# New orders on TensorE, VectorE and ScalarE, and the corner sums of gathered tiles on GpSimd

### What is the reference?

```python
def _dcn(h, woff, boff, w2, b2):
    off = conv3x3(h, woff) + boff
    o, mask = off[:, :18].reshape(B, 9, 2, H, W), sigmoid(off[:, 18:])
    y, x = o[:, :, 0] + base_y, o[:, :, 1] + base_x
    samp = _bilinear(h, y, x) * mask[:, None]     # 4 corners, each weighed by its nearness
    return einsum("bckhw,ock->bohw", samp, w2) + b2
h = relu(bn1(conv1x1(x, w1)))
h = relu(bn2(_dcn(h)))
x = relu(bn3(conv1x1(h, w3)) + x)                 # end of layer 1
q, k, v = wq @ x + bq, wk @ x + bk, wv @ x + bv   # layer 2
x = gamma * (softmax(q @ k) @ v) + x
```

### Which lines change?

Three things are changed.

GpSimd adds the corners. VectorE keeps the multiplication of a gathered tile, GpSimd does the two additions for tile t-1 after it has issued the gathers of tile t. VectorE's next multiplication waits for the sums, since the buffer is shared.

The orders of TensorE, ScalarE and VectorE in layer 1 are written anew. In the start of layer 1 the second half of the table is turned before the offsets, the first product runs all its chunks with the table's first part and then all with the second, and the first one-hot rows are made before the second part's other half and the mask. In the middle the spreads and the convolutions stand between the two halves of a product, and the turns of gathered tiles move.

In layer 2 the projections of groups 1 and 2 stand close together, ahead of the cross scores, and the second has its values in another bank.

```diff
         def v2_bank(g):
-            return (c1, a1, a1)[g]
+            return (c1, a1, d0)[g]
...
+            def add_corners(t):
+                pool.wait_ge(corners_weighed, t + 1)
+                pool.drain()
+                nc.gpsimd.tensor_tensor(weighed[:, :, 0:2 * R], weighed[:, :, 0:2 * R], weighed[:, :, 2 * R:4 * R], ALU.add)
+                pool.drain()
+                if t >= 2:
+                    pool.wait_ge(st_mm, t - 1)
+                nc.gpsimd.tensor_tensor(samples[:, t % 2, :].rearrange("p (k r) -> p k r", r=R), weighed[:, :, 0:R],
+                                        weighed[:, :, R:2 * R], ALU.add).then_inc(sample_ready, 1)
+                pool.drain()
...
                         bass.IndirectOffsetOnAxis(ap=rows_all[:, at:at + 1], axis=0)).then_inc(got_in, 16)
+                if t:
+                    add_corners(t - 1)
+            add_corners(TILES - 1)
...
+            def l1_first_product():
+                pe.wait_ge(part_one, SIDES)
+                for part in range(PARTS16):
+                    if part:
+                        pe.wait_ge(part_two, SIDES)
+                    for k in range(TCHUNKS):
+                        if part == 0:
+                            pe.wait_ge(hot_ready, k + 1)
+                        last = nc.tensor.matmul(hot_bank(0), table16[:, k, part, :], hots(0)[:, k, :],
...
@@ TensorE, layer 2: the waits
-                if g:
-                    pe.wait_ge(q2_ready, g)
-                    pe.wait_ge(k2_ready, g)
-                    pe.wait_ge(k2_copied, g)
-                    pe.wait_ge(v2_ready, g)
+                if g == 2:
+                    pe.wait_ge(weigh_done, PRODUCTS + 1)
...
-                if s > EARLY:
+                if s == EARLY:
+                    pe.wait_ge(v2_ready, 3)
+                else:
                     pe.wait_ge(queries_max, s - EARLY)
...
@@ TensorE, the order
             l1_offsets()
+            l1_table(1)
             l1_offsets_turn()
-            l1_table(1)
...
-            l1_product(1)
+            l1_product(1, 0, 6)
+            l1_corners_turn(0)
+            l1_product(1, 6)
             l1_asked(3)
-            l1_corners_turn(0)
             l1_spread(0)
...
-            l1_turn(2)
-            l1_product(5, 0, 4)
-            l1_conv(4)
-            l1_turn(3)
-            l1_product(5, 4, 6)
-            l1_spread(5)
-            l1_product(5, 6)
+            l1_product(5, 0, 4)
+            l1_conv(4)
+            l1_spread(5)
+            l1_turn(2)
+            l1_turn(3)
+            l1_asked(8)
+            l1_asked(9)
+            l1_product(5, 4)
...
-            l1_turn(4)
             l1_product(7, 0, 4)
             l1_conv(6)
-            l1_product(7, 4, 6)
             l1_spread(7)
-            l1_product(7, 6)
+            l1_turn(4)
             l2_project(0)
-            l1_turn(5)
+            l1_product(7, 4)
             l1_product(8, 0, 4)
             l1_conv(7)
+            l1_spread(8)
+            l1_turn(5)
...
             l1_conv3(2)
+            l2_project(1)
             l2_values_early(1)
-            l2_project(1)
+            l2_project(2)
             l2_cross_keys(4)
...
             l2_cross_queries(4)
-            l2_project(2)
...
@@ VectorE, the corner weights and the sums
-                dve.wait_ge(mask_exp, 1)
                 nc.vector.scalar_tensor_tensor(frac[:, :, :], offs[:, :, 0:YX], 0.5, low[:, :, :], ALU.add, ALU.subtract)\
                     .then_inc(frac_ready, 1)
+
+            def l1_mask():
+                dve.wait_ge(mask_exp, 1)
...
                 dve.wait_ge(got_in, 16 * DMA_TAPS * (t + 1))
+                if t:
+                    dve.wait_ge(sample_ready, t)
...
-                dve.drain()
-                nc.vector.tensor_tensor(weighed[:, :, 0:2 * R], weighed[:, :, 0:2 * R], weighed[:, :, 2 * R:4 * R], ALU.add)
-                dve.drain()
-                if t >= 2:
-                    dve.wait_ge(st_mm, t - 1)
-                nc.vector.tensor_tensor(samples[:, t % 2, :].rearrange("p (k r) -> p k r", r=R), weighed[:, :, 0:R],
-                                        weighed[:, :, R:2 * R], ALU.add).then_inc(sample_ready, 1)
-                dve.drain()
...
@@ VectorE, the order
+            l1_hot(0)
             l1_part_two(1)
-            l1_hot(0)
+            l1_mask()
             l1_corners()
             l1_corner_parts()
             l1_hot(1)
             l1_x1(0)
+            l1_hot(2, 0, 4)
             l1_weigh(0)
-            l1_hot(2)
+            l1_hot(2, 4)
             l1_x1(1)
+            l3_weights()
             l1_weigh(1)
-            l3_weights()
+            l1_hot(3)
             l1_samples(0)
-            l1_hot(3)
             l1_weigh(2)
+            l1_hot(4)
             l1_samples(1)
-            l1_hot(4)
             l1_weigh(3)
+            l1_hot(5)
             l1_samples(2)
-            l1_hot(5)
             l1_weigh(4)
+            l1_hot(6)
             l1_samples(3)
-            l1_hot(6)
             l1_weigh(5)
...
             l1_hot(8)
+            l1_weigh(7)
             l2_project(0)
-            l1_weigh(7)
             l1_samples(5)
```

More of the change, by code:

```diff
@@ L257, in build @@
         off4_mm, off4_copied, off_mm = sem("off4_mm"), sem("off4_copied"), sem("off_mm")
-        off_read, mask_exp, rows_ready = sem("off_read"), sem("mask_exp"), sem("rows_ready")
+        mask_exp, rows_ready, corners_weighed = sem("mask_exp"), sem("rows_ready"), sem("corners_weighed")
         got_in = sem("got_in")
@@ L708, in l1_corners_turn @@
                 last.then_inc(cw_mm, 1)
+            def l1_first_product():
[7 more added lines that the diff above has]
+                        last = nc.tensor.matmul(hot_bank(0), table16[:, k, part, :], hots(0)[:, k, :],
+                                                start=k == 0 and part == 0, stop=k == TCHUNKS - 1 and part == PARTS16 - 1)
+                last.then_inc(hot_mm, 1)
             def l1_product(i, first=0, end=TCHUNKS, piece=None):
                 if first == 0:
[L713 to L716, removed]
+                    if piece == 1:
                         pe.wait_ge(weigh_done, i)
@@ L1039, in _ @@
             l1_x1(0)
-            l1_product(0)
+            l1_first_product()
             l1_asked(2)
             l1_x1(1)
-            l1_product(1)
+            l1_product(1, 0, 6)
+            l1_corners_turn(0)
+            l1_product(1, 6)
             l1_asked(3)
-            l1_corners_turn(0)
             l1_spread(0)
-            l1_asked(4)
-            l3_weights()
[L1049 to L1053, removed]
+            l3_weights()
+            l1_spread(1)
+            l1_product(2, 0, 4)
+            l1_conv(0)
+            l1_spread(2)
+            l1_asked(4)
+            l1_product(2, 4)
+            l1_product(3, 0, 4)
             l1_conv(1)
-            l1_product(2, 6)
+            l1_conv(2)
+            l1_spread(3)
             l1_asked(5)
@@ L1058, in _ @@
             l1_turn(0)
[L1059 to L1063, removed]
+            l1_product(3, 4)
+            l1_product(4, 0, 4)
+            l1_conv(3)
+            l1_spread(4)
             l1_asked(6)
@@ L1066, in _ @@
             l1_turn(1)
[L1067 to L1071, removed]
+            l1_product(4, 4)
+            l1_product(5, 0, 4)
[3 more added lines that the diff above has]
+            l1_turn(3)
             l1_asked(8)
             l1_asked(9)
-            l1_turn(2)
-            l1_product(5, 0, 4)
-            l1_conv(4)
-            l1_turn(3)
-            l1_product(5, 4, 6)
-            l1_spread(5)
-            l1_product(5, 6)
+            l1_product(5, 4)
             l1_conv_dma(0)
@@ L1083, in _ @@
             l1_conv(5)
+            l1_spread(6)
             l1_conv3(0)
-            l1_product(6, 4, 6)
-            l1_spread(6)
-            l1_product(6, 6)
-            l1_turn(4)
+            l1_product(6, 4)
             l1_product(7, 0, 4)
             l1_conv(6)
-            l1_product(7, 4, 6)
             l1_spread(7)
-            l1_product(7, 6)
+            l1_turn(4)
             l2_project(0)
-            l1_turn(5)
+            l1_product(7, 4)
             l1_product(8, 0, 4)
             l1_conv(7)
+            l1_spread(8)
+            l1_turn(5)
             l2_scores(0)
             l2_scores(1)
-            l1_product(8, 4, 6)
-            l1_spread(8)
-            l1_product(8, 6)
+            l1_product(8, 4)
             l2_scores(2)
@@ L1106, in _ @@
             l1_conv(8)
-            l1_product(9, 4, 6, 0)
             l1_spread(9)
             l1_turn(6)
-            l1_product(9, 6, TCHUNKS, 0)
             l2_shift_early()
+            l1_product(9, 4, TCHUNKS, 0)
             l1_product(9, 0, TCHUNKS, 1)
-            l1_turn(7)
             l2_shifted_early(0)
             l2_shifted_early(1)
+            l1_turn(7)
+            l2_shifted_early(2)
             l1_conv_dma(1)
             l1_conv(9, 0)
```

(28 more changed lines are left out.)

### What did one profiled run look like?

How to read it: one execution, slowest core, us unless ns; L and a number is a source line. 1 busy time by engine, 2 the same in 40 slices (tenths; PEclk the granted TensorE clock), 3 DMA queues, 4 the chain that set the end, 5 groups by cost and what they waited for, 6 DMA issues and landing times.

```text
span 191.7 us, 2555 instructions; the slowest of 8 cores (185.4 to 191.7 us)
## 1 busy us (share of the span) xinstructions
PE 167.8 (88%) x915; PEld 101.9 (53%) x915; DVE 108.7 (57%) x272; ACT 80.3 (42%) x158; POOL 43.2 (23%) x54
## 2 busy tenths in 40 slices
PE   6999999997498799999685797896997999799994
PEld 1575653564453323443133234566964998378993
DVE  0757873352695759999464627423583017856531
ACT  2833557363512222344206011474405666666550
POOL 2034000200545755665570000006000003000000
PEclk9999999999999789999999579998599999999999
DMA  4330000001012111110110000000000000000001
GB/s 119 103 138 0 0 3 0 2 0 58 24 33 55 41 29 44 41 43 27 55 41 14 0 3 0 0 0 0 3 0 0 0 3 2 0 0 0 3 0 55
DMA packets 2332, 4.51 MB, mean 24 GB/s; under 512 B 656, under 2 KB 1296, under 8 KB 2320
## 3 DMA queue, kind: packets, MB, share of 16 engines
q0 software_dynamic: 1024, 2.10, 3.9%
q1 hardware_dynamic: 1008, 1.73, 2.9%
q10 hardware_dynamic: 288, 0.52, 0.8%
HBM read 3.82 MB, written 0.52 MB: 23 GB/s over the span
## 4 chain that ended last, share of the span: by engine, by line
PE 72%; DVE 10%; ACT 7%; issue 5%; DVEq 2%; DMA 2%; ACTq 0%
PE pd L725 18%; PE pd L966 4%; PE pq L588 3%; PE pa L747 3%; PE pc L602 2%; DMA x<-x_dram 2%; PE pd L602 2%; PE pq L823 2%; PE pq L953 2%; PE pa L534 2%; PE pq L873 2%; PE pa L873 2%; PE pq L541 2%; ACT cells L1244 2%; PE pc L737 2%
## 5 line engine op out<-in xcount | busy, mean ns | idle before, releaser
L502 POOL DMA_INDIRECT got<-cell_table,rows_all x32 | 31.6, 988 | 30.4 <-DMA got<-cell_table,rows_all 12.4
L725 PE MATMUL pd<-hot_late,table 128*128 128x512 f16 (+1 forms) x112 | 25.7, 368 | 0.0
L1184 ACT ACTIVATE corner_rows<-pc 128x512 f32<-128x512 f32 x10 | 6.0, 597 | 34.6 <-PE pc L737 31.0
L725 PE MATMUL pd<-expT,table 128*128 128x512 f16 x64 | 16.7, 409 | 3.9 <-DVE expT L1617 3.9
L725 PEld LDWEIGHTS pd<-hot_late,table 128*128 128x128 f16 x112 | 10.4, 102 | 11.7 <-issue 4.3
L1617 DVE TENSOR_SCALAR hot_late<-asked,wts 128x512 f16<-128x512 f16 x48 | 14.4, 371 | 0.6 <-issue 0.3
L725 PEld LDWEIGHTS pd<-expT,table 128*128 128x128 f16 x64 | 6.1, 103 | 12.3 <-issue 5.2
L1651 DVE TENSOR_TENSOR hot_weighed<-pd,corner_rows 128x512 f32<-128x512 f32 (+1 forms) x11 | 7.0, 639 | 9.8 <-ACT corner_rows L1184 5.7
L1225 ACT ACTIVATE expT<-pq 128x512 f32<-128x512 f32 x16 | 8.8, 599 | 5.3 <-PE pq L588 5.1
L1617 DVE TENSOR_SCALAR expT<-asked,wts 128x512 f16<-128x512 f16 x32 | 9.7, 376 | 0.1
L509 POOL TENSOR_SCALAR base<-x,gbv 128x512 f32<-128x512 f32 x2 | 3.1, 1564 | 28.7 <-ACT x L1304 28.7
(11 more groups left out here) (328 smaller groups left out, 356.3 us busy)
## 6 DMA issues: line engine op xcount, KB each, us to landing
wts<-weights_dram SPq DMA_DIRECT2D x1, 1006.0 KB, 5.6
x<-x_dram ACTq DMA_DIRECT2D x2, 256.0 KB, 4.7
got<-cell_table,rows_all POOLq DMA_INDIRECT x32
cell_table<-tabS SPq DMA_DIRECT2D x1, 256.0 KB, 2.4
out_dram<-got SPq DMA_DIRECT2D x1, 128.0 KB, 1.8
out_dram<-got SPq DMA_DIRECT2D x2, 64.0 KB, 1.5
wts<-weights_dram SPq DMA_DIRECT2D x1, 96.5 KB, 5.0
wts<-weights_dram SPq DMA_DIRECT2D x1, 71.5 KB, 3.9
```

The costliest lines, as they stand in the source:

```text
L502: nc.gpsimd.indirect_dma_start(got[:, t, k, :], None, table, bass.IndirectOffsetOnAxis(ap=rows_all[:, at:at + 1], axis=0)).then_inc(got_in ...
L725: last = nc.tensor.matmul(to, table16[:, k, part, :], hots(i)[:, k, own], start=k == 0 and part == 0, stop=k == TCHUNKS - 1 and part == PA ...
L1184: return nc.scalar.activation(to, bank, ACT.Copy)
```

### What were the times without the change?

| | |
|---|---|
| three runs | 192.97, 193.87, 216.8 us; median 193.87 |
| profiled execution | 193.55 us; its slowest core's span 191.7 us |
| spans of the eight cores | 185.4 to 191.7 us |
| PE busy | 167.8 us, 88% |
| DVE busy | 108.7 us, 57% |
| ACT busy | 80.3 us, 42% |
| POOL busy | 43.2 us, 23% |
| PE, 79 to 94 us | 15.00 of 15 us, granted clock 1.00 |
| PE, 62 to 68 us | 4.37 of 6 us, granted clock 0.74 |
| PE, 104 to 112 us | 5.22 of 8 us, granted clock 0.61 |
| PE, 132 to 146 us | 12.16 of 14 us, granted clock 0.76 |

### Did it help?

The kernel now needs 4.7% more time.

The kernel after takes 203.66 us (median of four runs, 201.89 to 206.73) against 194.41 us: a ratio of 1.0471, with a 95% interval of 1.0332 to 1.0611. It is slower by 9 us. Some executions of every kernel fall into a second state with a lower clock and a longer time, so from here on kernels are compared by the medians of their undisturbed executions: 202.8 us for the kernel after, and for the kernel before 193.2 us over all sessions (eleven executions, 190.1 to 195.0 us; 191.4 us in the two beside the first three experiments, 193.5 us in the six beside the last two). The profiled execution took 201.89 us, its slowest core's span is 200.1 us, where it was 191.7 us.

What follows compares the result with a forecast made beforehand. TensorE was taken as the bound, through its products and waits that lower its clock. Gains of 10.9 us less losses of 7.3 us left 3.6 us gained: 190.3 us predicted, between 184.5 and 195.5 us.

Steps and rivals of the forecast that it cites:

- The gains: Layer 1's start, the turns of tiles 4 and 5, and layer 2's projections: together 10.9 us saved.
- the earlier start of layer 1: In layer 1, the third product starts 1.7 us earlier and part of its low clock goes: 2.5 us saved together.
- shorter turns: TensorE's turns of tiles 4 and 5 wait 2 us instead of 5.9: 3.9 us saved, plus 2 us of low clock.
- the two projections side by side: In layer 2, a 1.6 us wait goes and perhaps as much low clock: 2.5 us saved together.
- A sum takes about 1.6 us: On GpSimd, a gathered tile's two additions take 0.9 and 0.46 us, about 1.6 us with drains.
- The step that failed: On GpSimd, tile 3's sum stands behind tile 4's gathers and is ready near 89 us, ahead of product 5's second half.
- The start of the third group: On GpSimd, the third group of gathers must wait for the first sum, until near 70 us.
- 5 us of stall: Loss on TensorE, which turns tile 3 ahead of product 5's second half: 5 us of waiting past the savings.
- 1.5 us of clock: Loss on TensorE counted with the stall: 1.5 us for lowered clock.
- 0.8 us for tile 6: Loss from the slower sum of tile 6 on GpSimd: 0.8 us.
- The way to the other side: GpSimd's adds take twice the estimate, late groups delay the next: near 198 us; chance of slower by over 2%: 0.13.

Runs made afterwards that it cites:

- the first three experiments: Whole change with VectorE adding, 183.9 us; kernel before with only the additions on GpSimd, 213.3 us; whole change without the drain before the first addition, 197.4 to 202.4 us.
- the last two: New orders with VectorE adding plus unread additions on GpSimd, 191.0 us; whole change with GpSimd adding only tiles 4 to 7, 190.9 us.

### Why was the prediction wrong?

The main cause of the slowdown is that the two additions of each gathered tile were given to GpSimd, between its groups of gathers. The new orders with the sums left on VectorE took 183.9 us, 7.5 to 9.3 us less than the kernel before (191.4 us beside them, 193.2 us over all sessions); the sums moved to GpSimd in the old orders took 213.3 us, 20 to 22 us more; both together take 202.8 us. The forecast was 190.3 us, in a range that ended at 195.5.

- *The gains: 10.9 us from the earlier start of layer 1, shorter turns and the two projections side by side.* With the sums put back on VectorE the kernel gained 7.5 to 9.3 us: most of it, but less than forecast. The third product started at 61.4 us there, before at 64.7, and its eight matmuls took 1.9 us in place of 3.5. The turns of tiles 4 and 5 waited 1.3 us, where 2 were forecast to be left of 5.9; but that of tile 3 waited 1.7 us where it had not waited before, so all turns together still waited 4.6 us of the 7.0. The wait of 1.6 us between the projections was gone.
- *A sum takes about 1.6 us on GpSimd with its drains.* This was mis-sized. The additions themselves measured 0.77 and 0.50 us, less than estimated; VectorE took 0.43 and 0.29. The section "Engine selection" of the page "GPSIMD Engine Reference" of the Trainium skill says that an addition of two tiles is about twice as slow on GpSimd; the trace agrees, with 1.7 to 1.8. But with the drain ahead of it a sum ended 3.1 to 3.5 us after the last gather. So the slower adder costs 0.55 us a tile (1.27 us for the pair against 0.72), and the drain ahead of it 1.8.
- *The step that failed: the sum of tile 3 is ready near 89 us, since it stands behind the gathers of tile 4.* The queue was seen, its length was not. The start of the third group was put near 70 us and measured at 71.05 us: GpSimd waited 7.1 us for VectorE's first product, as foreseen. From there the 89 us come out if a round of gathers still takes the 6.6 us that it had before, as if a sum fitted into the 1.8 us in which a group lands. It doesn't: a drain ahead of the addition lasts until 1.8 to 1.9 us after the last gather's end, about as long as the landing had taken; only then come the additions, and then 0.77 us in place of 0.3 ahead of the next gather. The two rounds that follow took 9.3 and 8.9 us. So tile 3's sum came at 97.0 us: 1 us for the later start, 5 us for the two longer rounds and 1.8 us for the drain ahead of the addition make up the 8 us. TensorE stood 8.2 us before its turn. Of the 20 us from 80 to 100 us it was busy 9.1, VectorE 4.0 and ScalarE 2.2, and the granted clock was 0.68 on average; with VectorE adding TensorE was busy 18.4 at 0.91.
- *5 us of stall, 1.5 us of clock and 0.8 us for tile 6: 7.3 us.* The cost was 18.9 us. The turns waited 20.5 us, where they waited 4.6 us with VectorE adding in the same orders. Tiles 1 and 2 alone cost 5.9 us of waiting (3.1 and 2.8) and weren't in the sum at all: with VectorE adding TensorE turned tiles 0 to 2 at 70.0, 75.0 and 79.6 us, and rounds of 8.9 us cannot keep up with that. Tiles 5 and 6 waited 2.6 us each.
- *The way to the other side: 198 us if the additions took twice their estimate and every late group delayed the next, with tile 3 then 5 us later and tiles 5 and 6 stalled again.* It came out on that side and further, and much as told: a sum with its drain took about twice the 1.6 us, the groups delayed each other, tile 3 was 8 us later, and tiles 5 and 6 stalled. Only the reason differs: it was the drain, and not the additions, that took longer than estimated. All of slower by over 2% had been given a chance of 0.13.

Two shares of the 18.9 us can be told apart. With VectorE adding, and GpSimd making the same additions for nobody, the kernel took 191.0 us: 7.1 us is what the additions cost by their time on GpSimd, nearly all of it by delaying the gathers. The other 11.8 us come from handing over: the third group waits for VectorE's product of the first tile (it started 20.9 us after the first group, where it was 15.8 us with the additions made for nobody), each sum waits behind the next tile's four gathers (tile 2's product was ready at 80.4 us, its sum at 88.5), and VectorE's next product waits for the sum, 5.7 us in all. It also feeds on itself: VectorE, held up by TensorE, had no product of tile 4 ready, and GpSimd stood still for another 6.5 us ahead of that sum. How the 11.8 us divide among these wasn't tried. With the sums of the last four tiles on GpSimd and the first four on VectorE the kernel took 190.9 us, so about 11.9 us come only with the first four tiles, among them tile 3, which TensorE turns right after tile 2. These shares are differences of medians from three sessions, in which the kernel before took 191.4 to 193.9 us, so they are good to a us or two.

Why a drain lasts as long as it does is not shown outright. That it ends about when the group has landed rests on two likenesses: of lengths (1.7 to 1.9 us after the last gather, against 1.7 to 1.8 us of waiting for the landing in the kernel before), and of times (with the additions made for nobody, VectorE's product, released by the landing, started twice and GpSimd's addition 0.3 us later each time). With the drain ahead of the first addition left out, the one ahead of the second ended at the same distance from the last gather.

### What carries over to other kernels?

An engine that is busy 23% of the time is no spare adder if it is the one that issues transfers in rounds: count the new length of its round, with every drain, and hold it against the pace at which the results are consumed. Here, with VectorE adding, TensorE turned eight tiles from 70.0 to 114.9 us, one every 6.4 us on average and the first three 4.8 us apart. Rounds of 6.6 us could feed that, since they had a head start; rounds of 8.9 us could not. Work that is handed to another engine takes its place in that engine's order, so ask what stands in front of it and who waits behind, and time the two halves of a mixed change apart: here a gain of 7.5 to 9.3 us was hidden under a loss of about 20.

### What was not expected of the hardware?

- Ahead of an addition on GpSimd a drain behind indirect gathers took 1.8 us (1.81 to 1.90 us in three rounds), though the addition touched nothing of theirs. Without it the addition started 0.02 us after the gather's end (70.84 to 70.86 us).
- The first gather after additions and their drain started 0.77 us after the last of them, a gather after a gather 0.27 to 0.30 us.
- With GpSimd's additions beside it, VectorE's addition of 256 columns took 0.79 us in two of eight tiles, where it took 0.43 us without (the kernel in which GpSimd adds for nobody).
- After the wait of 8.17 us TensorE was granted 0.50 of its clock (1.2 GHz) from 97.0 to 98.4 us, 0.72 to 100.9 us, which mixes the two levels, and 1.00 (2.4 GHz) to 103.0 us, though it was busy in all three stretches. Its eight matmuls from 98.40 us on took 2.49 us and the next eight 1.83 us. The windows of that stretch (the number behind the busy times is the granted clock):

```profile
97.00:98.40 1.40, 1.33 (x6) 0.97 (x7) 0.00 (x0) 0.81 (x2) 0.63 (x2) 0.50 0.00 0
98.40:100.90 2.50, 2.50 (x11) 0.83 (x10) 0.00 (x0) 0.76 (x2) 1.96 (x3) 0.72 0.20 51
100.90:103.00 2.10, 2.10 (x12) 0.77 (x12) 2.07 (x7) 1.11 (x2) 1.21 (x2) 1.00 0.12 33
```
